# Attention and mixture-of-experts layer on eight cores: a fourth spare weight buffer, and another order of the weight gathers

## The diff under test

Pair 3 gets an alternate buffer too (`spare3`), for which small buffers are moved: the gathered tokens `xg` become four separate tiles, two of them in constants that are no longer read. In the loop over the blocks, pairs 0 and 1 of the next group are asked for ahead of the s block's gathers instead of among them, pair 2 ahead of the s block's down weights, and pair 3 behind them; the gather of pair 3 at the end of a group is gone. In the last stage the reload of shared pairs 4 and 5 moves from ahead of all x1 rows to behind rows 2 and 3.

```diff
-NSP = 3
+NSP = 4
-HSM = 4096
+HSM = 2048
...
-    spare2 = sb("spare2", 8192, BF16, off=h0 + 16384)
+    spare2 = sb("spare2", 8192, BF16, off=h0 + 8192)
+    spare3 = sb("spare3", 8192, BF16, off=h0 + 24576)
...
+    xg = [sb("xg0", 1024, BF16, off=f0 + 28672), sb("xg1", 1024, BF16, off=f0 + 28672 + 2048),
+          sb("xg2", 1024, BF16, off=spent), sb("xg3", 1024, BF16, off=spent + 2048)]
...
             shared_again(3)
-            sy.wait_ge(s_dmm, D_OF[NBLK])
-            for s in (4, 5):
-                shared_again(s)
...
                 sy.dma_start(out=xfs(u), in_=X1F[f * 128:(f + 1) * 128, :]).then_inc(s_xe[u % 3], 16)
+                if f in (2, 3):
+                    sy.wait_ge(s_dmm, D_OF[NBLK])
+                    shared_again(f + 2)
...
                 inside = nb < NBLK and not FIRST[nb]
+                more = kind(b) == "b" and GRP[b] < NG - 1
+                if more:
+                    ahead(nb, 0)
+                    ahead(nb, 1)
                 if inside:
                     gather_first_two(nb)
                     gather_pair(nb, 2)
-                    if kind(b) == "b" and GRP[b] < NG - 1:
-                        ahead(nb, 0)
                     gather_pair(nb, 3)
-                    if kind(b) == "b" and GRP[b] < NG - 1:
-                        ahead(nb, 1)
+                if more:
+                    ahead(nb, 2)
                 if late(b - 1) and not FIRST[b]:
                     gather_down(b)
                 if inside and not late(b):
                     gather_down(nb)
-                    if kind(b) == "b" and GRP[b] < NG - 1:
-                        ahead(nb, 2)
+                if more:
+                    ahead(nb, 3)
                 if nb < NBLK and FIRST[nb]:
-                    gather_pair(nb, 3)
                     gather_down(nb)
```

More of the change, by code:

```diff
@@ L138, in sb @@
         return nc.alloc_sbuf_tensor_at(name, [128, cols], dtype, offset=off)
+    cf0 = pos[0]
     cf = sb("cf", CF_N)
+    oh1 = sb("oh1", 128)
     cbt = sb("cbt", CB_N, BF16)
@@ L155, in build_program @@
     wga = sb("wga", 128, BF16)
-    oh1 = sb("oh1", 128)
     oh2 = sb("oh2", 128)
@@ L217, in build_program @@
     x1b = sb("x1b", 2 * 1024, BF16, off=f0)
-    xgt = sb("xgt", 4096, BF16, off=f0)
-    xg = sb("xg", 4096, BF16, off=f0 + 8192)
+    xgt = sb("xgt", 4096, BF16, off=f0 + 8192)
+    assert pos[0] == f0 + 34816 and f0 == h0 + 32768
     tb = sb("tb", 2048, off=f0 + 8192)
@@ L226, in build_program @@
     sg = sb("sg", 1024, BF16, off=f0 + 32768)
+    spent = (cf0 + 4 * CF_AT["idf"][0] + 63) // 64 * 64
+    assert spent + 4096 <= cf0 + (4 * CF_N + 63) // 64 * 64 + 512
+    xg = [sb("xg0", 1024, BF16, off=f0 + 28672), sb("xg1", 1024, BF16, off=f0 + 28672 + 2048),
+          sb("xg2", 1024, BF16, off=spent), sb("xg3", 1024, BF16, off=spent + 2048)]
     ohl = sb("ohl", 4096, BF16, off=f0)
@@ L314, in build_program @@
         block = stack.enter_context(nc.Block())
-        spares = [spare0, spare1, spare2]
+        spares = [spare0, spare1, spare2, spare3]
         def pair_buf(seq, s):
@@ L354, in pair_free @@
                     gp.wait_ge(s_x2st, 16)
-                if s == 2:
+                if s >= 2:
                     gp.wait_ge(s_dmm, D_A)
@@ L495, in gather_x @@
                     gp.indirect_dma_start(
-                        out=xg[0:m, (t % 4) * 1024:(t % 4 + 1) * 1024], out_offset=None, in_=XG[:],
+                        out=xg[t % 4][0:m, :], out_offset=None, in_=XG[:],
                         in_offset=bass.IndirectOffsetOnAxis(idxx[0:m, col:col + 1], 0)).then_inc(s_xg[t % 4], 16)
@@ L966, in xg_transpose @@
                         mm = te.transpose(bankb(6 + c)[:, k * m:(k + 1) * m],
-                                          xg[0:m, (t % 4) * 1024 + k * 128:(t % 4) * 1024 + (k + 1) * 128], idb[0:m, 0:m])
+                                          xg[t % 4][0:m, k * 128:(k + 1) * 128], idb[0:m, 0:m])
                     mm.then_inc(s_tmm, 1)
@@ L1831, in expert_rows @@
                 local(ve.scalar_tensor_tensor(xn, xn, FAR, xs, ALU.mult, ALU.add))
-                local(ve.scalar_tensor_tensor(xk, xk, FAR, xs, ALU.mult, ALU.add))
                 settle()
-                for s0, s1, rows in ((1, NSP, xn), (NSP, 4, xk)):
-                    local(ve.tensor_tensor(wv6[:, :, s0:s1], per_head(rows, s1 - s0), over(cfs("wrow")[:, s0:s1], NBLK), ALU.add))
+                local(ve.tensor_tensor(wv6[:, :, 1:NSP], per_head(xn, NSP - 1), over(cfs("wrow")[:, 1:NSP], NBLK), ALU.add))
                 settle()
@@ L1987 @@
 CF_N = 0
-for _n, _w in (("idf", 128), ("trif", 128), ("sufx", 128), ("onesf", 128), ("wrt", 256), ("sum4", 8), ("wga", 128), ("bgb", 64),
-               ("rbb", 8), ("sel", 1), ("eps", 1), ("mhalf", 1), ("pref", 32), ("tok", 1), ("io", 128), ("e7", 8), ("e0", 8), ("wrow", NPAIR),
+for _n, _w in (("sel", 1), ("eps", 1), ("mhalf", 1), ("pref", 32), ("tok", 1), ("io", 128), ("e7", 8), ("e0", 8), ("wrow", NPAIR),
                ("caps", 4 * NG), ("part", 4 * NG), ("ksz", 4 * NG), ("srk", NBLK), ("six", NBLK), ("ssz", NBLK), ("stb", NBLK),
-               ("nfirst", NBLK)):
+               ("nfirst", NBLK), ("idf", 128), ("trif", 128), ("sufx", 128), ("onesf", 128), ("wrt", 256), ("sum4", 8),
+               ("wga", 128), ("bgb", 64), ("rbb", 8)):
     CF_AT[_n] = (CF_N, _w)
```

## What the kernel has to compute

```python
# x: (1, 16384, 1024) float32
y  = linear_attention(x)          # 16 heads of 64, per-step gates: S = g*S + k v^T ; y = q S
x1 = layernorm(x + y @ Wo.T)
shared = (silu(x1 @ Wg_s.T) * (x1 @ Wu_s.T)) @ Wd_s.T      # inner width 2048
probs  = sigmoid(x1 @ Wr.T + rb)                            # 8 experts
scores, idx = top_k(probs, 2)
out = shared
for e in range(8):
    out += cw[..., e] * ((silu(x1 @ Wg[e].T) * (x1 @ Wu[e].T)) @ Wd[e].T)
return layernorm(x1 + out)
```

## Where the time went without the edit

| | |
|---|---|
| three runs | 1722.39, 1734.28, 1910.47 us; median 1734.28 |
| profiled execution | 1717.19 us; span of its slowest core 1715.6 us |
| spans of the eight cores | 1694.6 to 1715.6 us |
| TensorE / VectorE / ScalarE / GpSimd busy | 91% / 39% / 22% / 17% |
| routed stage | about 745 to 1517 us |
| TensorE waits there: m and t gate/up (L891) for gathers | 17.5 us in 6 and 8.6 us in 3 |
| same: b down (L865) for down weights | 9.2 us in 5 |
| last stage: TensorE (L854) for VectorE (L1529) | 9.3 us in 1 |

### Profiler output for the unedited kernel

How to read it: one execution, slowest core, us unless ns; L and a number is a source line. 1 busy time by engine, 2 the same in 40 slices (tenths; PEclk the granted TensorE clock), 3 DMA queues, 4 the chain that set the end, 5 groups by cost and what they waited for, 6 DMA issues and landing times.

```text
span 1715.6 us, 32043 instructions; the slowest of 8 cores (1694.6 to 1715.6 us)
## 1 busy us (share of the span) xinstructions
PE 1557.9 (91%) x12000; PEld 869.7 (51%) x12000; DVE 672.6 (39%) x1375; ACT 383.2 (22%) x739; POOL 289.6 (17%) x317
## 2 busy tenths in 40 slices
PE   5999999988989999999989989998998989997995
PEld 2444545444444444746647456473664747443442
DVE  2445777776754760212212121221212112115775
ACT  2233454454432110111112111120111112111100
POOL 3000000000000000123232132222322121211331
PEclk9999999999989999999999999999999999998998
DMA  9999999999999929983946939579394965199764
GB/s 160 186 146 111 151 152 147 150 147 149 147 150 197 267 96 170 254 162 65 216 115 156 195 74 214 119 173 187 69 221 107 218 145 162 41 310 307 253 210 158
DMA packets 73796, 285.60 MB, mean 166 GB/s; under 512 B 23472, under 2 KB 28464, under 8 KB 66736
## 3 DMA queue, kind: packets, MB, share of 16 engines
q0 software_dynamic: 50192, 189.35, 63.7%
q1 hardware_dynamic: 23456, 94.21, 16.3%
HBM read 1005.94 MB, written 91.23 MB: 640 GB/s over the span
## 4 chain that ended last, share of the span: by engine, by line
PE 59%; DMA 24%; DVE 7%; issue 6%; ACT 3%; POOL 1%; DVEq 0%; ACTq 0%; POOLq 0%; SPq 0%
PE PS L854 17%; PE PS L609 11%; PE PS L891 9%; PE PS L865 8%; DMA ring<-WB,idxw 7%; DMA ring<-WALL,idxw 5%; PE PS L925 4%; PE PS L876 3%; DMA spare<-WALL,idxw 3%; DMA SA<-xf 3%; PE PS L740 3%; DMA xp<-XPW 2%; DMA xf<-X1F 2%; DVE qhat L1373 1%; ACT eu L1079 1%
## 5 line engine op out<-in xcount | busy, mean ns | idle before, releaser
L1187 ACT ACTIVATE sg<-PS 128x512 bf16<-128x512 f32 (+1 forms) x264 | 130.2, 494 | 585.5 <-PE PS L854 327.1
L865 PE MATMUL PS<-ring,hbuf 128*128 128x512 bf16 x1024 | 228.9, 386 | 15.2 <-DMA ring<-WB,idxw 9.2
L854 PE MATMUL PS<-xb,ring 128*128 128x512 bf16 x1024 | 226.1, 383 | 17.0 <-DVE hbuf L1529 14.3
L1529 DVE TENSOR_TENSOR hbuf<-sg,PS 128x256 bf16<-128x256 bf16 (+1 forms) x192 | 97.8, 510 | 258.3 <-PE PS L854 255.4
L865 PEld LDWEIGHTS PS<-ring,hbuf 128*128 128x128 bf16 x1024 | 101.0, 99 | 140.3 <-issue 25.3
L854 PEld LDWEIGHTS PS<-xb,ring 128*128 128x128 bf16 x1024 | 100.4, 99 | 141.1 <-issue 24.4
L1529 DVE TENSOR_TENSOR hq<-sg,PS 128x512 bf16<-128x512 bf16 x72 | 49.5, 688 | 246.7 <-PE PS L891 156.3
L854 PE MATMUL PS<-xgt,ring 128*128 128x256 bf16 x1280 | 142.4, 273 | 1.6 <-ACT xgt L1205 1.5
L504 POOL DMA_INDIRECT ring<-WALL,idxw x83 | 82.3, 992 | 326.2 <-DVE idxw L1837 129.2
L891 PE MATMUL PS<-ring,xgt 128*64 128x512 bf16 (+1 forms) x944 | 122.0, 392 | 14.0 <-DMA ring<-WALL,idxw 12.4
L854 PEld LDWEIGHTS PS<-xgt,ring 128*128 128x128 bf16 x1280 | 124.6, 98 | 17.0 <-issue 2.8
(11 more groups left out here) (284 smaller groups left out, 1912.5 us busy)
## 6 DMA issues: line engine op xcount, KB each, us to landing
WB<-WALL POOLq DMA_DIRECT2D x16, 2048.0 KB, 89.1
ring<-WSH POOLq DMA_DIRECT2D x6, 2048.0 KB, 59.5
WSB<-ring SPq DMA_DIRECT2D x6, 2048.0 KB, 22.2
YS<-xf SPq DMA_DIRECT2D x24, 512.0 KB, 16.2
ring<-WSB SPq DMA_DIRECT2D x6, 2048.0 KB, 22.2
xf<-XR SPq DMA_DIRECT2D x16, 512.0 KB, 14.3
X1F<-xf SPq DMA_DIRECT2D x16, 512.0 KB, 14.5
xf<-X1F SPq DMA_DIRECT2D x16, 512.0 KB, 5.3
```

The lines of the kernel that those rows point to most:

```text
L854: mm = te.matmul(bank(2 * up + c % 2, 0, n), pair_buf(seq, q)[:, up * 4096 + k * 512 + ii * 128:up * 4096 + k * 512 + (ii + 1) * 128], rhs ...
L865: mm = te.matmul(bank(4 + 2 * (c % 2) + oh), hbuf[:, ki * hst + c * 128:ki * hst + c * 128 + 128], ring[s][:, w0:w0 + 512], start=(ki == 0 ...
L1187: sc.activation(sg[:, (m % 2) * 512:(m % 2) * 512 + n], bank(m % 2, 0, n), AF.Silu).then_inc(s_sg, 1)
L1529: ve.tensor_tensor(hout, sg[:, (m % 2) * 512:(m % 2) * 512 + n], bank(2 + m % 2, 0, n), ALU.mult).then_inc(s_h, 1)
```

## A guess before measuring

TensorE was taken to bound the routed stage, busy 90 to 96%, waiting mostly for weights from one first-in, first-out queue. 1734 + 42 - 6 = 1770, less some for queue gaps: 1763 us, range 1718 to 1790.

## Measured

New time over old: 1.0277, so slower.

The kernel became slower: 1780.07 us median (1771.98 to 1835.02, 4 runs) against 1732.9 us (1722.39 to 1910.47, 4 runs); ratio 1.0277, 95% interval 1.0201 to 1.0354. The longest run of each kernel was in a slower state, with a lowered clock on some cores, and stays out of the ratio. The profiled execution took 1771.98 us, its slowest core 1770.4 us against 1715.6 us. In the changed kernel L861 is a b block's gate and up, L872 its down, L883 an s block's gate and up, L898 that of an m or t block, L510 a weight gather.

The account below looks back on a forecast made before the run.

Parts of the forecast that it names:

- Two halves: Routed stage: pairs 0 and 1 delay the s block by 5 us; the fourth pair moves the m block from 989.5 to 995.5.
- the full gathers would begin later: Routed stage, each group: full work starts at about 928 instead of 918.77, and the same 12 MB end some 6 us later.
- The wait before the s block: Routed stage: pairs 0 and 1, 12.6 us each, stand ahead of the s block's empty gather; a new wait of 5 us.
- the wait before the b block's down pass would go: Routed stage: down weights land sooner, ending a wait of about 1.8 us, 9.2 us in five.
- The last stage was set at 6 us back: End of kernel: x1 rows no longer queue behind two shared pairs (TensorE lost 9.3 us), later SA rows do; 6 us gained.
- The sum: Whole kernel: 1734 + 42 - 6 = 1770 us, before the allowance that brought it to 1763 us.
- queue gaps: Whole kernel: gaps in the queue may be overstated, so the forecast was lowered from 1770 to 1763 us.
- the routed stage was to grow by 42 us: Routed stage: seven groups, each 6 us later, cost 42 us.

Follow-up runs that it names:

- old places and four pairs: Changed kernel, but pairs 0, 1 and 2 asked for at their old places, pair 3 right behind pair 2: 1811.52 us, ratio 1.0535 to the kernel before.
- new places and three pairs: Kernel before, but next group's pairs 0 and 1 ahead of the s block's gathers, pair 2 ahead of its down weights; three spare buffers: 1779.76 us, ratio 1.0396.

## Looking back

### Why the kernel became slower, and why the forecast held in direction and range

**The main cause.** All weight gathers go through one queue in program order. Inside a group most of them move nothing, because the block has the expert of the block before, but a block still waits until its own empty gather has landed, and that lands only after the full ones asked for ahead of it. The change put more full gathers ahead of empty ones that are waited for. In the changed kernel's trace an empty gather took 39.20 us to land, and TensorE waited 83.7 us in seven before s blocks, where it had waited none; waits for weights rose from 38.5 to 92.4 us on the slowest core, by 53.9 us, and its span grew by 54.8 us. With all the new buffers and the changed last stage but the old order of gathers the kernel took 1715.13 us (ratio 0.9957 of before), so the order is the whole of it.

The Trainium skill, page "DMA: Bandwidth & Descriptors", section "Two DMAs through the same engine are not ordered", says that within one queue of one DMA engine descriptors start in order, though they are pipelined and no order of completion is promised across engines. The traces fit the first half: the empty gather landed at 1001.9 us, only once the 8.4 MB of full gathers ahead of it had had their time.

**Two halves, each enough.** The forecast had both. Asking for pairs 0 and 1 of the next group ahead of the s block's gathers, alone and with three spare buffers, gave waits of 72.2 us before s blocks and 1.0396 of before. Asking for the fourth pair behind the third, instead of at the end of the group before, with all else at its old place in the queue, gave 17.2 to 19.8 us before each first m block: 1811.52 us against 1715.13 us, 1.0535 of before. Together they gave 1.0277. Against the first half (interval 1.0286 to 1.0506, that of both halves 1.0201 to 1.0354) no difference is shown; against the second it is clear, and the traces suggest two reasons, neither tried by itself: when the s block has waited, the backlog has drained further by the time the m block comes, and pairs 0 and 1 follow the down weights without the gap that the old places left (windows of the kernel with old places and four pairs show a DMA share of 0.63 there for 6 us). From the ask for the b block's down weights to the start of the first m block it is 63.2 us before (926.67 to 989.82), 76.1 us with the old places and four pairs (962.96 to 1039.04), 72.5 us in the changed kernel (955.63 to 1028.17).

**That it is mainly the place and not the load** was shown by one ask: in the kernel with the old places and four pairs (1811.52 us) the fourth pair was asked for some 22 us later, behind the first m block's empty gathers. It then took 1761.08 us; the first m block's wait fell from 17.5 to 3.3 us in the group read, and a wait of 3.2 us appeared before the second m block. Waits for weights fell from 134.6 to 66.5 us on the slowest cores; with pair 3 at the end of the group they are 36.7 us.

**The steps of the forecast.** It said 1763 us, 29 us more than the 1734 it started from (range 1718 to 1790), with slower by over 2% as likeliest; 1780.07 us was measured, 47 us more than 1732.9.

- That the full gathers would begin later, because pair 3 is not asked for at the end of the group, held: the first full gather is now the down weights. The forecast set the later end at 6 us a group; from the ask for the down weights to the first m block the two traces give 9.4 us more (72.5 less 63.2). This term was set too small: pair 3 had been asked for 7.9 us ahead of the down weights (918.77 and 926.67), and from the first full ask to the landing of the m block's empty gather it is 70.7 us before and 72.2 us after, for the same 12.6 MB. The whole 7.9 us were lost, and 1.5 us more of transfer came on top.
- The wait before the s block was set at 5 us and measured 11.4 us in the group read, 12.0 us in the mean of seven. The two full pairs were taken at 12.6 us each, with nothing beside them. In the trace they took from 970 to 1001 us, 31 us for two, while the windows count 5.3 MB moved there (6 us each at 205, 156, 169, 174 and 181 GB/s) for 4.2 MB of pairs: the other fifth was the end of the down weights and other transfers.
- That the wait before the b block's down pass would go (9.2 us in five) held: none is left on that core.
- What was not counted is the lower clock behind a long wait: TensorE's granted clock fell to 0.50, its level of 1.2 GHz, while it stood idle, and the s block's first pass took 9.2 to 9.8 us instead of 7.1. Seven of these are some 17 us; before, four first passes behind shorter waits took 8.4 to 9.7 us, 7 us in all, so about 10 us net. The page "TensorE: Matmul & The Clock Gate" of the Trainium skill, section "What's actually happening", tells of the same two levels, with the lower one as the state after idleness.
- The last stage was set at 6 us back. Alone it measured 0.9989 (0.9964 to 1.0014), 2 us of 1726 with 4 us either way, so 6 us is at the edge of what the runs allow: TensorE's wait fell by 4 to 7 us on seven cores and stayed on the one that then was slowest, where VectorE waited 11.6 us for SA rows behind the moved pairs. In the changed kernel's trace the stage took 12.8 us less on the slowest core (198.7 to 185.9) and 7.9 us less in the mean of the eight (195.1 to 187.2).
- The sum came to 1770 us, and 7 us were taken off for queue gaps that might be overstated. No row stood behind that, and the measured time lies above the sum.

So the mechanism and the direction were right and the prices too low: the routed stage was to grow by 42 us and grew by 62.1 us on the slowest core, by 49.9 us in the mean of the eight. Part of that miss was offset by a last stage that gained more in this trace than was forecast, which is luck; the wide range took in the rest.

**What stays open.** Cores differ: before s blocks core 6 waited 85.4 us, core 0 35.7 us, with the same program. This goes with the new places of pairs 0 and 1. With them, all waits for weights lie from 58.6 to 92.4 us over the cores of the changed kernel; with the old places and four pairs they are far longer but nearly equal, 125.9 to 134.6 us. Why the gathers of some cores land sooner was not tested. Nor was a kernel with four spare buffers in which the fourth pair is asked for at the end of the group, or one with the prefetches on another queue.

### What to carry to other kernels

A transfer that moves nothing is not free if it is waited for: its price here was the backlog ahead of it in its queue. Before asking for data sooner, list what stands behind it in the same queue and when that is needed, and put large prefetches behind the last small one that something soon waits for. A spare buffer only helps if the transfer into it also fits a stretch in which the queue is idle; here the idle stretch was the end of the group, which the kernel already used.

### What the runs showed of the hardware beyond this

- A clock penalty comes with most waits, not only with a cold start, and not in proportion to their length. With the fourth pair a block later, a wait of 3.32 us was followed by a first pass of 10.01 us at a granted clock of 0.50, and one of 2.67 us by a pass of 7.10 us, which is full speed; with the old order of gathers a wait of 2.00 us was followed by a pass of 8.78 us, again from a clock of 0.50. Waits of 11 to 14 us were followed by passes of 8.4 to 9.9 us in every timeline read. So the true price of a wait was up to 3 us above what the table of waits shows.
- The changed kernel spread the cores: their spans lay from 1694.6 to 1715.6 us before and from 1720.0 to 1770.4 us after, though all run the same program. It is not the length of the waits that does it: with the old places and four pairs TensorE waited longest of all, and the spans lay within 23.2 us (1786.6 to 1809.8). With the new places and three pairs they lay 70.5 us apart (1705.1 to 1775.6). The slowest core decides: there the changed kernel's routed stage took 62.1 us more, in the mean of the eight cores 49.9 us.
